# One graph transformer layer on one core: neighbour sums by gathered bfloat16 rows, run with attention inside the expert iterations

**Trace summary.** The page is one execution under the profiler, slowest core; times in us unless marked ns, Lnnn a source line. Parts: engine busy times, 40 slices in busy tenths (PEclk is TensorE's granted clock), DMA queues, the critical chain, the costliest instruction groups (busy, mean ns, idle before and its releaser), DMA issues.

```text
span 1164.0 us, 17281 instructions
## 1 busy us (share of the span) xinstructions
PE 1013.8 (87%) x4922; PEld 668.4 (57%) x4923; DVE 872.9 (75%) x3032; ACT 338.8 (29%) x668; POOL 198.0 (17%) x263
## 2 busy tenths in 40 slices
PE   2989999989999999998898897989898989897606
PEld 1556565655555555544566665767676666675404
DVE  3433232078776676676989999999999999999991
ACT  1111111111111111113462625353535362625020
POOL 3022121000000000012332322222222222232000
PEclk9989999989999999999997878888878787878566
DMA  7500000040000000000000000000000000000000
GB/s 226 151 1 0 0 0 0 5 176 1 0 0 0 0 0 0 0 1 1 1 1 1 10 0 9 0 9 0 9 0 9 0 9 0 9 1 10 1 9 9
DMA packets 5921, 19.10 MB, mean 16 GB/s; under 512 B 469, under 2 KB 1223, under 8 KB 4485
## 3 DMA queue, kind: packets, MB, share of 16 engines
q1 hardware_dynamic: 4945, 17.97, 4.7%
q10 hardware_dynamic: 948, 0.79, 0.3%
HBM read 16.19 MB, written 2.56 MB: 16 GB/s over the span
## 4 chain that ended last, share of the span: by engine, by line
PE 58%; DVE 29%; issue 8%; ACT 2%; DMA 2%; POOL 1%; DVEq 1%; SPq 0%; ACTq 0%; POOLq 0%
PE ps L1018 10%; PE ps L1103 9%; PE ps L1173 9%; PE ps L1261 6%; PE ps L1116 6%; DVE arena L906 4%; PE ps L1043 3%; DVE side L845 3%; DVE arena L844 3%; PE ps L1208 3%; PE ps L1124 2%; DVE arena L901 2%; DVE side L840 2%; DVE side L849 2%; DVE side L852 2%
## 5 line engine op out<-in xcount | busy, mean ns | idle before, releaser
L1173 PE MATMUL ps<-wbig,xnT 128*125 128x512 f32 x320 | 169.2, 678 | 2.0 <-ACT xnT L456 2.0
L741 DVE TENSOR_SCALAR arena<-iotaN,ecol 125x1254 f16 x200 | 108.8, 544 | 65.5 <-PE ps L1103 38.3
L1261 PE MATMUL ps<-arena 128*128 128x16 f16 x1260 | 118.9, 243 | 30.8 <-issue 23.0
L1261 PEld LDWEIGHTS ps<-arena 128*128 128x128 f16 x1260 | 118.2, 232 | 36.6 <-issue 28.5
L1103 PE MATMUL ps<-arena 125*125 x600 | 116.7, 343 | 10.0 <-issue 7.4
L1173 PEld LDWEIGHTS ps<-wbig,xnT 128*125 128x125 f32 x320 | 68.9, 223 | 84.4 <-issue 82.0
L1208 PE MATMUL ps<-knT,side 128*125 128x256 f32 x320 | 84.8, 412 | 26.0 <-ACT side L477 26.0
L1103 PEld LDWEIGHTS ps<-arena 125*125 x600 | 80.7, 135 | 45.9 <-issue 27.1
L1116 PE MATMUL ps<-arena,side 125*125 125x512 f32 x200 | 88.5, 597 | 0.7 <-ACT side L432 0.7
L1208 PEld LDWEIGHTS ps<-knT,side 128*125 128x125 f32 x320 | 62.7, 201 | 43.3 <-issue 27.9
L332 POOL TENSOR_TENSOR side<-side 128x500 f32<-128x500 f32 x40 | 48.4, 1211 | 177.5 <-ACT side L477 177.5
(11 more groups left out here) (211 smaller groups left out, 1711.1 us busy)
## 6 DMA issues: line engine op xcount, KB each, us to landing
wbig<-in_w_first SPq DMA_DIRECT2D x5, 1024.0 KB, 19.8
wbig<-in_w_ffn SPq DMA_DIRECT2D x5, 1024.0 KB, 8.9
out<-gnn SPq DMA_DIRECT2D x10, 250.0 KB
xs<-in_x SPq DMA_DIRECT2D x1, 2000.0 KB
projT<-in_w_proj SPq DMA_DIRECT2D x1, 1024.0 KB, 16.8
up<-in_e_up SPq DMA_DIRECT2D x1, 1024.0 KB, 17.6
xs<-in_x SPq DMA_DIRECT2D x2, 250.0 KB
arena<-in_keys ACTq DMA_DIRECT2D x1, 256.0 KB, 12.5
```

The lines of the kernel that those rows point to most:

```text
L741: nc.vector.tensor_scalar(S1[:, ds(slot, 1), u, :].rearrange("p a n -> p (a n)"), iotaN[0:T, :], ecol[:, ds(first + n * GC + u, 1)], None, ...
L1173: nc.tensor.matmul(ps[0:T, j % 2, :], yT[:, k, :], WqT[:, j, k, :], start=(k == 0), stop=False)
L1261: last = nc.tensor.matmul(ps[:, 5 + q // 32, 16 * (q % 32):16 * (q % 32) + 16], Lh_flat[:, q::64], Hh[:, part, :, :, q].rearrange("p q a - ...
```

**Timings so far.**

- median of 3 runs: 1166.07 us (1165.95 to 1166.87)
- profiled execution: its own time: 1165.77 us
- profiled execution: span, mean granted TensorE clock: 1164.0 us, 0.884
- TensorE busy: 1013.8 us (87%)
- VectorE busy: 872.9 us (75%)
- ScalarE / GpSimd busy: 338.8 us (29%) / 198.0 us (17%)
- DMA, whole span: 19.10 MB, 16 GB/s

**Task.**

```python
edge_index = jnp.stack([src, dst])
xn = _layernorm(x, axis=-1)
x = x + gnn(xn, edge_index, ...) + mix(xn[None], ...)[0]
x = x + ffn(_layernorm(x, axis=-1)[None], ...)[0]

def gnn(node_feature, edge_index, W_l, b_l, W_r, gamma, beta):
    h = _layer_norm(node_feature, gamma, beta)
    summed = jax.ops.segment_sum(h[src], dst, num_segments=n)
    cnt = jax.ops.segment_sum(jnp.ones((src.shape[0],), h.dtype), dst, num_segments=n)
    mean = summed / jnp.maximum(cnt, 1.0)[:, None]
    return jax.nn.relu(mean @ W_l.T + b_l + h @ W_r.T) + node_feature

def mix(x, qkv_weight, proj_weight, proj_bias):        # 16 heads, linear attention
    q, k, v = relu(x @ Wq.T), relu(x @ Wk.T), x @ Wv.T
    vk = jnp.einsum('bnhc,bnhd->bhcd', v_pad, kf)      # v_pad: v and a column of ones
    vk_q = jnp.einsum('bnhd,bhcd->bnhc', qf, vk)
    proj_input = vk_q[..., :-1] / (vk_q[..., -1:] + EPS)
    return proj_input @ proj_weight.T + proj_bias

def ffn(hidden_states, ...):                           # product keys, 8 heads, top 16 of 256 + 256
    q = layernorm(hidden_states @ Wq.T + bq)
    sc0, ix0 = top_k(l2norm(q0) @ l2norm(keys0).T, 16); sc1, ix1 = (the same for q1, keys1)
    fs, pos = top_k(sc0[..., :, None] + sc1[..., None, :], 16); fi = ix0 + ix1 at pos
    act = gelu(hidden_states . expert_down[fi]) * softmax(fs)
    return sum(act * expert_up[fi])
```

**Patch.** The count matrix, its copies, its transposes and the product with P are gone. Stage one splits P into three bfloat16 parts whose sum is P, and stores them as rows of 1,536 values (3 KB) in HBM; R, the padded x and qT are stored there too, and what the iterations need is loaded back a tile at a time. Edges come in chunks of 128. For each chunk GpSimd issues an indirect DMA that fetches the 128 source rows (384 KB) into one of six buffers; VectorE builds only the 128 x 128 one-hots of the destinations, six chunks in one instruction; TensorE multiplies them by the three parts into one PSUM bank and by a column of ones for the degree. Tiles 0 and 1 are summed before the expert iterations, and tile i+2 in iteration i, before the queries and scores of tile i+1. The first group of six chunks of a tile is issued at the end of the iteration before. Denominators, projection and x1 of tile i+2 stand in iteration i as well. The second scratch copy in the top-k (x2) is dropped: scores are replaced in place, and the search for the indices comes ahead of the replacement.

```diff
+            def gather_group(k, column, s):                                  # GpSimd
+                nc.gpsimd.tensor_copy(islot[:, s, :], icol[:, ds(column, GC)]).then_inc(index_step, 1)
+                pool.wait_ge(index_step, k + 1)
+                for u in range(GC):
+                    pool.wait_ge(slots_free, k * GC + (u + 2 + GC * (RING - 2)))
+                    pool.sem_inc(sums_open, 1)
+                    nc.gpsimd.indirect_dma_start(
+                        rows[:, u, :], None, planes[:, :],
+                        bass.IndirectOffsetOnAxis(ap=islot[:, s, u:u + 1], axis=0)).then_inc(rows_loaded[u], 16)
...
             def prologue():
+                gather_first(0)
+                gather_rest(0)
+                gather_first(1)
+                gather_rest(1)
+                inverse_deviation(0)
+                inverse_deviation(1)
+                gather_first(2)
                 stats(0, 0)
...
                 if n is not None:
                     stats(n, 0)
                     stats(n, 1)
+                if n2 is not None:
+                    gather_rest(n2)
...
                     inverse_norms(n)
+                if n3 is not None:
+                    gather_first(n3)
...
             def iteration1(i, u, more=True):                                # ScalarE
                 act.wait_ge(mm_ready, i * 5 + 1)
-                nc.scalar.activation(P[:, ds(i, 1), :], ps[0:T, 2:3, :], ACT.Copy).then_inc(p_out, 1)
+                act.wait_ge(plane_stored[u], (i - u) * 8 + 1)
+                nc.scalar.activation(parts[:, u, 0, :], ps[0:T, 2, :], ACT.Copy).then_inc(p_high, 1)
+                act.wait_ge(p_out, i + 1)
+                nc.scalar.activation(parts[:, u, 1, :], rest, ACT.Copy).then_inc(p_middle, 1)
...
                 with dve.Fori(0, groups) as n:                              # VectorE, onehots(m)
                     k = before + n
                     slot = k % RING
-                    for u in range(GC):
-                        if u % 2 == 0:
-                            dve.wait_ge(onehots_free, k * 2 + (u // 2 + 1))
-                        nc.vector.tensor_scalar(S1[:, ds(slot, 1), u, :].rearrange("p a n -> p (a n)"), iotaN[0:T, :],
-                                                ecol[:, ds(first + n * GC + u, 1)], None, ALU.is_equal)
...
+                    dve.wait_ge(slots_free, k * GC + 1)
+                    nc.vector.tensor_tensor(
+                        D1[:, ds(slot, 1), :, :].rearrange("p a u n -> p (a u) n"),
+                        iotaN[:, ds(m * T, E)].unsqueeze(1).to_broadcast([E, GC, E]),
+                        ecol[:, ds(first + n * GC, GC)].unsqueeze(2).to_broadcast([E, GC, E]), ALU.is_equal)\
+                        .then_inc(onehots_ready, 1)
...
+            def attend(m, need, done):
+                dve.wait_ge(den_out, m + 1)
+                dve.wait_ge(q_loaded, m * 16 + 16)
+                k = done(nc.vector.reciprocal(den, den))
+                need(k)
+                nc.vector.tensor_tensor(pin, qm, den, ALU.mult).then_inc(pin_ready, 1)
...
+            def iteration(i, p, n, n2, n3):
+                if n2 is not None:
+                    onehots(n2)
                 for h in range(1, H):
                     if p is not None:
                         sort_scores(i, h)
                     if p is not None and h == 4:
                         apply_weights(p)
+                    if n2 is not None and h == 5:
+                        add_neighbours(n2, need, done)
+                        attend(n2, need, done)
                 pair_and_weigh(i, n, n2)
...
+            def gathered_sum(m):                                            # TensorE
...
+                with pe.Fori(0, groups) as n:
+                    k = before + n
+                    slot = k % RING
+                    pe.wait_ge(onehots_ready, k + 1)
+                    for u in range(GC):
+                        pe.wait_ge(rows_loaded[u], k * 16 + 16)
+                        d_ap = D1[:, ds(slot, 1), u, :].rearrange("p a n -> p (a n)")
+                        nc.tensor.matmul(degree, d_ap, onesb[:, 0:1], start=False, stop=False,
+                                         skip_group_check=True)
+                        for j in range(3):
+                            last = nc.tensor.matmul(ps[:, 7, :], d_ap, rows[:, u, D * j:D * j + D], start=False,
+                                                    stop=False, skip_group_check=True)
+                        last.then_inc(slots_free, 1)
...
+            def iteration(i, p, n, n2, n3):
                 if p is not None:
                     pe.wait_ge(nvar_ready, i + 1)
                     expert_weights(p)
+                if n2 is not None:
+                    if p is None:
+                        pe.wait_ge(gelu_ready, 1)
+                    else:
+                        pe.wait_ge(G_ready, p + 2)
+                    gathered_sum(n2)
+                    denominators(n2)
                 if n is not None:
-                    body(n, i, p)
+                    body(n, i, p, n2)
```

More of the change, by code:

```diff
@@ L31, in build @@
     PAIRS = ((0, 1), (1, 2), (2, 3), (3, 4), (4, 5), (5, 8), (8, 16))
-    GC = 4
+    GC = 6
+    GC_SHIFT = 10
+    GC_INVERSE = -(-2 ** GC_SHIFT // GC)
     GROUPS_MAX = -(-NC // GC)
-    RING = 2
+    RING = 3
     LO, HI = 64, 8
@@ L58, in build @@
         up = sb("up", [128, KC, D])
[L59 to L62, removed]
+        x1 = sb("x1", [T, 3, D])
+        arena = sb("arena", [128, 29368])
+        side = sb("side", [128, 3752])
+        xs = arena[0:T, 0:5120].rearrange("p (t d) -> p t d", d=D)
         R = arena[0:T, 5120:10240].rearrange("p (t d) -> p t d", d=D)
-        qT = arena[:, 10240:15240].rearrange("p (g n) -> p g n", n=N)
@@ L75, in build @@
[L75 to L79, removed]
+        qT = arena[:, 10240:15240].rearrange("p (n w) -> p n w", n=NT)
+        parts = arena[0:T, 15240:16776].bitcast(BF16).rearrange("p (u s c) -> p u s c", u=2, s=3)
+        kS = arena[0:T, 16776:17288]
+        vS = arena[0:T, 17288:17800]
+        xn = arena[0:T, 17800:18312]
+        xh = arena[0:T, 18536:19048]
@@ new lines, in build @@
+        rest = arena[0:T, 19048:19560]
+        bl_bc = arena[0:T, 19560:20072]
+        pb_bc = arena[0:T, 20072:20584]
+        Mb = arena[:, 20584:21096].rearrange("p (g c) -> p g c", g=4)
+        keysN = arena[:, 21096:21608].rearrange("p (o d) -> p o d", o=4)
+        bmask = arena[:, 21608:21736]
+        keys_raw = arena[:, 21768:22280].rearrange("p (o d) -> p o d", o=4)
+        bqf = arena[0:H, 22280:22536]
+        dst_f = arena[0:CH, 22536:22792].rearrange("p (h t) -> p h t", h=2)
+        bq_parts = arena[0:H, 22792:23176].bitcast(BF16).rearrange("p (s e) -> p s e", s=3)
@@ new lines, in build @@
+        Rm = arena[0:T, 18536:19048]
+        xm = arena[0:T, 19048:19560]
+        qm = arena[:, 19560:20060].rearrange("p (g t) -> p g t", g=4)
+        gnn = arena[0:T, 20072:20584]
+        dp = arena[:, 20584:21096]
+        den, projS = dp[:, 0:4 * T].rearrange("p (g t) -> p g t", g=4), dp[0:T, :]
+        fs = arena[0:T, 21096:21224].rearrange("p (h r) -> p h r", h=H)
+        posi = arena[0:T, 21224:21352].bitcast(U32).rearrange("p (h r) -> p h r", h=H)
+        fi = arena[0:T, 21352:21480]
@@ L80, in build @@
+        fs_rows, fi_rows = arena[0:TP, 21096:21224], arena[0:TP, 21352:21480]
+        rows = arena[:, 21736:26344].bitcast(BF16).rearrange("p (u c) -> p u c", u=GC)
+        D1 = arena[:, 26344:27496].bitcast(BF16).rearrange("p (s u n) -> p s u n", s=RING, u=GC)
+        icol = arena[:, 27496:27496 + NC + GROUPS_MAX * GC].bitcast(U32)
+        Kb = arena[:, 27832:28344].rearrange("p (g c) -> p g c", g=4)
+        bq3 = arena[0:65, 28344:29368].bitcast(BF16)
+        wmem = side[:, 2548:3752]
         ends_row = wmem[0:NT, 0:2 * NC].rearrange("p (s c) -> p s c", s=2)
@@ L216, in iterations @@
             prologue()
[L217 to L230, removed]
+            iteration(0, None, 1, 2, 3)
+            with eng.Fori(1, NT - 3) as i:
+                iteration(i, i - 1, i + 1, i + 2, i + 3)
+            iteration(NT - 3, NT - 4, NT - 2, NT - 1, None)
+            iteration(NT - 2, NT - 3, NT - 1, None, None)
+            iteration(NT - 1, NT - 2, None, None, None)
         block = ctx.enter_context(nc.Block())
@@ L252, in _, with load_tile, store_tile @@
                 sp.dma_start(bq3[32 * r:32 * r + 1, :], bq_parts[:, r, :]).then_inc(bq_ready, 16)
+            with sp.Fori(0, NT // 2) as i2:
+                for u in range(2):
+                    sp.wait_ge(p_low, i2 * 2 + (u + 1))
+                    sp.dma_start(planes[ds((i2 * 2 + u) * T, T), :],
+                                 parts[:, u, :, :].rearrange("p s c -> p (s c)")).then_inc(plane_stored[u], 16)
+                    sp.wait_ge(r_out, i2 * 2 + (u + 1))
+                    sp.dma_start(R_kept[ds((i2 * 2 + u) * T, T), :],
```

(144 more changed lines are left out.)

347 lines of the change are left out of this document (111 added, 236 removed).

**Effect.** Change in run time: +14.3%.

The changed kernel takes 1331.38 us (median of 4 runs, 1330.81 to 1334.14) against 1166.01 us before: ratio 1.1434, 95% interval 1.142 to 1.1448. It is slower by 165 us. The prediction had the direction, and its range ended at 1250 us.

What follows compares the result with a forecast made beforehand. Stage two was taken as bound by TensorE, and both big engines as nearly full in the iterations. 1166 us less 210 us saved plus 240 us for eight longer iterations gave about 1195 us, range 1120 to 1250 us.

Steps and rivals of the forecast that it cites:

- the price of an iteration: Each of eight expert iterations pays for a tile and grows from 58.5 us by about 30 us, 240 us in eight.
- Removed stage: Stage two goes, some 290 us with its edges; its replacement ahead of the iterations costs 80 us; about 210 us saved.
- The new stand for applied weights: In each iteration, TensorE stands some 8 us before the new sum until VectorE has applied the weights.
- The length of the sum: Per iteration, 18 chunks on TensorE, six prefetched and twelve at DMA pace: 20 to 24 us.
- The floor of 13 us for the products: In a tile's sum, 18 chunks of three 512-column products on TensorE take 13 us at full clock.
- a stand of VectorE of 16 to 20 us: In each iteration VectorE sorts one head during the sum, then waits for the denominators about 16 to 20 us.
- its 12 us of new work: VectorE's own added work in each iteration: 12 us, the 3.2 us reciprocal being the largest.
- The strongest way to the other side: Gathers run ahead, sum 13 us at full clock, iteration grows only 21 us: 1125 us; chance of over 0.2% faster 0.27.

**Why the prediction had the direction and missed the size.**

The forecast was 1195 us (1120 to 1250), slower: 210 us saved ahead of the expert iterations, and eight iterations longer by about 30 us each. Measured were 1331 us. The saving was 174 us and the eight iterations cost 340 us (42.5 us each), so both terms missed in the same direction, by 36 and by 100 us. The failed step is the price of an iteration: the sum of a tile was put at 20 to 24 us and took 28.5 us, and TensorE's own new work and waiting behind the sum, 7.4 us, was put at nothing.

**The main cause.** The neighbour sum stands in a row on TensorE between the expert weights and the queries and scores of the next tile, and little else runs beside it: VectorE was busy 3.6 of its 28.5 us. So the iterations that sum a tile grew by 42.4 us on average, to 101 us, far more than the removed stage had cost per tile (28.5 us). This was shown by taking the sum out by steps. Without gathers, on resident rows, the sum shrank by 12.6 us and the iteration with it (kernel 1198 us). Without the products as well the iteration was 81.6 us (kernel 1122 us), and only there did the kernel come below 1166 us. Even then 23 us an iteration were left over the 58.6 us of before, 6 us of them the rest of the sum, where the forecast had 8 us beside the sum.

**Removed stage (210 us forecast, 174 us measured).** The transposes that open the expert part came 197.6 us earlier. The forecast took 1.3 us for a gathered chunk, from the bandwidth of the first 50 us, and put 80 us on all that replaces the stage ahead of the iterations. The two sums there ran 38.8 and 30.4 us on TensorE for 18 chunks each, 1.9 us a chunk, and between them denominators, a stand of 9.1 us and the projection took 17 us more. The rest of tile 0's queries then waited 15 us, while GpSimd stood and then issued the next tile's gathers ahead of the statistics: when the first queries of tile 1 were through the gain was down to 174 us.

**The new stand for applied weights (8 us forecast).** Right: 6.5 to 7.7 us. TensorE has spread the weights in 12 us, and VectorE needs its new one-hots, four heads and the application first. With the sum put ahead of that wait the kernel took 1270 us instead of 1331 us, 9.1 us less an iteration. The stand itself was 7.3 us on average, and the sum ran in 27.1 instead of 28.5 us, with a granted clock of 0.81 instead of 0.75: together 8.7 us.

**The length of the sum (20 to 24 us forecast, 28.5 us measured).** The floor of 13 us for the products was near: on resident rows the whole sum took 15.9 to 17.4 us. The waits for gathered rows were 8.0 us. The granted clock in the sum was 0.75 of full; after the stand, and again after the longest wait for rows, chunks came every 1.30 us, later ones every 0.67 us. So a wait costs more than its length. The mis-sized part is mostly the gather: 12.6 us of the iteration instead of 7 to 11 us.

**What the sum left out.** The forecast counted a stand of VectorE of 16 to 20 us and its 12 us of new work, and no new work of TensorE behind the sum. VectorE's work was right (11.6 us), its longest stand was 26.8 us, and neither sets the time: with the neighbour and attention steps two heads later, 7 us of that stand went, and the time stayed at 1330 us. Denominators (1.0 us) and projection (3.4 us) lie on TensorE's row, and so does a wait of 6.07 us. It comes out of a loop through four engines: TensorE projects, ScalarE copies 4 us later behind its code spreading, VectorE sums and takes statistics, GpSimd raises them to a power and only then squares the third pair of heads, for which TensorE stands. The wait is not new time in full: TensorE waited 7.25 us in this part of the iteration against 4.3 us before, 3.0 us more. With that order on GpSimd turned round, on top of the earlier sum, the wait fell to 1.66 us, one of 4.01 us for VectorE came up behind it, and an iteration was 2.9 us shorter (kernel 1249 instead of 1270 us). Denominators, projection and the longer waits are 7.4 us an iteration; with the sum's 28.5 us and the stand of 6.5 us they make the 42.4 us.

**The strongest way to the other side (1125 us, gathers ahead of TensorE).** It was priced too well, at 21 us an iteration: with rows always there an iteration still grew by 30 us and the kernel took 1198 us, 32 us more than before. In this order of work even free gathers would not have turned the result.

**The pace of the gathers.** With a third of the bytes and the same products the kernel took 1299 us: two thirds of the bytes are worth 32 us, in proportion all of them 49 of the 133 us that the gathers cost. GpSimd issues one every 1.25 us. Its program also waits until the second group of six has landed before it issues the third. In one iteration TensorE stood 0.98 us at the change to the second group and 4.60 us at the change to the third. The page "DMA: Bandwidth & Descriptors" of the Trainium skill, section "Anatomy of one DMA — SWDGE (gpsimd) path", gives about 2.0 us plus bytes / 436e3 for a DMA issued there; by that an estimate for 393,216 bytes is 2.9 us and for 131,072 bytes 2.3 us. The traces have 4.5 and 2.8 us. A line through these two medians, an estimate, has the same 2.0 us fixed, but 2.5 us for the bytes of the larger gather where the page gives 0.9 us.

**What stays open.** No run took out GpSimd's wait for the landing of the second group, or fetched more than one group ahead. In no run was the sum taken out whole, with its stand, denominators and projection, so their shares are read from TensorE's timeline. No order that was tried came below 1166 us with the whole computation. Resident rows together with the two better orders were not run either; if the 133 us of the gathers came off the 1249 us in full, which is an estimate, that kernel would take about 1116 us, so faster gathers and a better order together could still turn the result.

**What to carry to other kernels.**

A stage in which TensorE is busy at full clock is not a gap to be filled by merging: its 28.5 us a tile became 42.4 us a tile inside iterations that had no room. Before moving work into a pipeline, write down the row of the engine that takes it in program order, with every wait that the new place adds behind it, and price that row, not the longest wait seen elsewhere: cutting a 26.8 us wait on VectorE by 7 us was worth nothing. For gathers through a few buffers count the issue and the landing of every refill, and not only the bytes.

**What the runs showed of the hardware.**

An indirect DMA's issue on GpSimd took 0.95 us as a rule and up to 2.92 us beside some instructions of VectorE. Timelines of GpSimd and of VectorE, kernel after:

```profile
283.66 2.92 POOL L371 DMA_INDIRECT arena<-planes,islot  x1 [0.31 <-issue]
```

```profile
284.17 2.28 DVE L1025 COPY arena<-iotaN 128x4096 f16<-128x4096 f16 x1
```

The issue began 0.51 us before the copy and ended at 286.58 us, 0.13 us after the copy ended at 286.45 us. The page "SBUF — State Buffer" of the Trainium skill, section "Who interferes with whom", says that a copy of VectorE can hold a port pair which it shares with GpSimd for its whole length, and that the other then blocks. These two rows agree with it. A copy is not the only case: in each of seven iterations the first gather's issue took 2.80 us and began beside a tensor_tensor of VectorE with two inputs in SBUF (4,096 f16 elements, 2.28 us; in one of them issue 681.65 to 684.45 us, tensor_tensor 681.17 to 683.45 us). What this cost the kernel was not measured.

After a stand TensorE ran at the lower clock for a while. Windows of the kernel after, the last group of one sum, ahead of which TensorE had waited 4.60 us for rows (behind GpSimd's busy time stands the granted clock):

```profile
724.34:728.40 4.06, 3.55 (x11) 0.93 (x12) 0.00 (x0) 0.00 (x0) 2.52 (x3) 0.51 0.91 327
728.40:732.17 3.77, 2.89 (x16) 0.82 (x15) 0.00 (x0) 0.00 (x0) 0.00 (x0) 1.00 0.42 137
```

Timeline of TensorE, the degree products that open the chunks at the start of the same sum, which followed a stand of 6.5 us:

```profile
708.26 0.21 PE L1181 MATMUL ps<-onesb,arena 128*128 128x1 bf16 x1
...
709.56 0.21 PE L1181 MATMUL ps<-onesb,arena 128*128 128x1 bf16 x1
...
711.71 0.17 PE L1181 MATMUL ps<-onesb,arena 128*128 128x1 bf16 x1
...
712.38 0.17 PE L1181 MATMUL ps<-onesb,arena 128*128 128x1 bf16 x1
```

The early chunks are 1.30 us apart, the later ones 0.67 us, close to the ratio of TensorE's two levels of 1.2 and 2.4 GHz; the granted clock was 0.51 and then 1.00 of full in the windows above.
